# The last chunk of a four-layer kernel: own instruction lists, products shared between POOL and DVE, ranks taken one chunk earlier, and a new start of the expert stage

## Chip, cores, metric

One Trainium2 chip, one core. The metric is the device time of one execution in microseconds. Lower is better.

## What is computed

The input x has 8 sequences of 1,024 tokens with 128 features, so 8,192 tokens. Four layers follow each other, each with a residual and a layer norm after it:

```python
x = _layernorm(x + linear_attention_block(x))   # 16 heads, with its own MLP and norms
x = _layernorm(x + tanh(x @ W0 @ W1 @ W2 + bias))
x = _layernorm(x + attention_over_heads(x))     # per token: softmax over the 16 heads
x = _layernorm(x + expert(x))                   # 8 experts, each token uses the best one
```

In the third layer every token has its own 16 by 16 matrix of scores between heads. In the fourth, `idx = argmax(softmax(xf @ Wg + bg))` picks one expert of 8, and only its two matrices (with a GELU between them) count for the token.

## The kernel before

The tokens are cut into 16 chunks of 512 (4 tiles of 128). The first three layers run as a software pipeline over steps `s`: in step s the first layer works on chunk s, its MLP on chunk s-2, the tanh layer on s-3, the attention over heads on s-4 (`LAG_HEADS`), its output on s-5 (`LAG_OUT`), the gate on s-6 (`LAG_GATE`), the ranks on s-7 (`LAG_RANK`), the scatter on s-8 (`LAG_ROUTE`). Each engine has one list of calls for a step, `body(st)`, in an order written by hand; the same list is used for all 24 steps, and a call whose chunk does not exist issues nothing. `st.back()` is the step before: a call with it finishes work of the last step. Everything is synchronised by semaphores; each engine takes its instructions strictly in order.

**Attention over heads.** Per tile j of a chunk: PE makes q, k, v (`heads_qkv`), DVE multiplies q by k (`heads_qk`, L1326, 2,048 products per partition) and sums (`heads_scores`, L1338); DVE and ACT do the softmax by pairs of tiles (`softmax_top`, `softmax_sub`, `prob_exp`, `softmax_total`, `softmax_inv`). POOL multiplies the probabilities by v (`weigh`, L1666, four instructions of 512 for one tile, into `pv[j]`). PE sums each `pv[j]` by 16 transposes that accumulate in one bank (`o_sums`, L470). DVE scales (`oT_scale`, L1385), PE applies the output matrix and the residual (`s5_mm`), ACT squares, POOL takes the power -1/2 (`rsqrt_of`, L1636), ACT scales (`x4_act`).

**Routing.** PE turns the chunk (`x4T_mm`) and makes the gates (`gate_mm`). For each pair of chunks (0, 1), (2, 3), ... DVE finds the chosen expert (`choose`, five small operations, L1394 to L1404), PE counts how many tokens before each one chose the same expert (`rank_mm`), and DVE turns that into a row number (`places`, L1418 to L1430, in the middle of its list). POOL scatters the tokens by expert into a DRAM table `routed` (`scatter`, one indirect DMA per tile, L1702, 64 in all). Each expert has a region of its own.

**The table.** After the last ranks DVE works out for each of 72 slots (tiles of up to 128 tokens of one expert) its expert, its first row, and which tokens to skip: 25 operations, L1473 to L1518, some of them over 512 or 576 values per partition. It gives the slot's row number to SP (`rows_ready`) and then the rest (`skips_ready`).

**The expert stage.** 18 groups of 4 slots. SP loads 4 register values and issues 4 DMAs per group (`load_rows`, L445 and L452). PE turns the rows (`yT_mm`), applies the first matrix (`layer1`), turns the GELU's result (`hT_mm`), applies the second (`layer2`); DVE copies between them, takes statistics (L1544, L1548) and works out the inverse root itself by three Newton steps of three small operations each (`result_scale`, L1558 to L1577); ACT scales into `result` (L1135), and POOL scatters each tile to the output by an indirect DMA (`store`, L1715, 72 in all). PE's order for a group is `layer1(g)`, `yT_mm(g+1)`, `layer2(g-1)`, `hT_mm(g)`. PE begins when `skips_ready` is set.

## Time and profile before

| | us |
|---|---|
| median of 3 runs | 731.39 (730.39 to 731.93) |
| the profiled execution | 728.87 |
| its span, first to last instruction | 727.1 |
| busy in the span | PE 609.9, DVE 588.2, POOL 540.5, ACT 462.2 |

The profile covers one execution. Its span is the time from the first to the last instruction, and 1.8 us lie around it. Times of rows are measured from the start of the span. A row of the timeline gives start, duration, engine, line, operation, the tile written and those read, the number of instructions grouped in it, and in brackets how long the engine had been idle before and what released it. PE is the matrix engine, PEld its loads of stationary operands, DVE the vector engine, ACT the scalar engine, POOL the general one, SP the one that here only issues DMAs. The chain of waits is the chain of work that ended last, followed back from the last instruction.

### The profile page before, as it was taken

How to read it: one execution, taken by the hardware profiler on the slowest of the kernel's cores; microseconds unless marked ns; L12 is line 12 of the kernel's file. 1: busy time of each engine (PE TensorE's matmuls, PEld its weight loads, DVE VectorE, ACT ScalarE, POOL GpSimd, SP SyncE). 2: the span in 40 equal slices, each digit the busy share in tenths (PEclk: the TensorE clock that was granted, in tenths of full speed). 3: DMA queues.
4: the chain of work that ended last, by engine and by line, in shares of the span. 5: the costliest groups of instructions: out<-in, count | busy, mean ns of one | idle time of the engine just before them, and what ended most of it. 6: DMA issues, size and time to landing. Idle time of an engine off the chain costs nothing.

```text
span 727.1 us, 14496 instructions
## 1 busy us (share of the span) xinstructions
PE 609.9 (84%) x4443; PEld 521.0 (72%) x4443; DVE 588.2 (81%) x1303; ACT 462.2 (64%) x1598; POOL 540.5 (74%) x553
## 2 busy tenths in 40 slices
PE   5677799999999999999999999999865714887850
PEld 4555578988898898888889898887654613876740
DVE  5412799999999999999999999999989351798990
ACT  3357778887878878787887878878643120344330
POOL 5011277879689899998999989899998860377774
PEclk9899999999999999999999999999988865999995
DMA  6010000000010101101010100000000012233310
GB/s 189 6 58 30 30 1 29 2 30 30 1 41 5 46 2 45 32 14 45 1 46 9 37 24 9 30 2 17 8 7 16 15 39 64 72 107 96 106 50 22
DMA packets 22036, 25.72 MB, mean 35 GB/s; under 512 B 4560, under 2 KB 15275, under 8 KB 21960
## 3 DMA queue, kind: packets, MB, share of 16 engines
q1 hardware_dynamic: 16840, 14.08, 6.7%
q0 software_dynamic: 5120, 10.70, 4.5%
q8 instruction: 38, 0.62, 0.3%
q14 instruction: 38, 0.31, 0.1%
HBM read 15.68 MB, written 9.58 MB: 35 GB/s over the span
## 4 chain that ended last, share of the span: by engine, by line
PE 57%; POOL 16%; DVE 12%; issue 7%; ACT 4%; DMA 1%; SPq 0%; POOLq 0%; DVEq 0%; ACTq 0%
PE bank L466 40%; PE bank L470 18%; POOL pv L1666 9%; POOL routed L1702 3%; POOL rstd L1636 3%; DVE stats L1544 2%; DVE pv L1524 1%; DVE qk L1538 1%; DVE root_sq L1570 1%; DVE root_fix L1572 1%; POOL out L1715 1%; DVE root L1574 1%; DVE mean_var L1548 1%; ACT x L889 1%; DVE score L1338 1%
## 5 line engine op out<-in xcount | busy, mean ns | idle before, releaser
L1666 POOL TENSOR_TENSOR pv<-prob_e,v_tok 128x512 f32<-128x512 f32 x256 | 290.3, 1167 | 21.8 <-ACT prob_e L1018 21.6
L1636 POOL TENSOR_TENSOR rstd<-var_eps,minus_half 128x4 f32<-128x4 f32 x80 | 82.0, 1025 | 86.1 <-ACT var_eps L857 86.1
L1326 DVE TENSOR_TENSOR qk<-bank,q_tok 128x2048 f32<-128x2048 f32 x64 | 143.3, 2279 | 2.9 <-ACT v_tok L1008 2.9
L1338 DVE TENSOR_REDUCE score<-qk 128x256 f32<-128x2048 f32 x64 | 143.0, 2275 | 0.0
L470 PE MATMUL bank<-ident,pv 128*128 128x128 f32 x1096 | 136.8, 277 | 5.0 <-POOL pv L1666 4.2
L470 PEld LDWEIGHTS bank<-ident,pv 128*128 128x128 f32 x1096 | 124.6, 144 | 12.3 <-POOL pv L1666 6.1
L1715 POOL DMA_INDIRECT out<-pv,out_row x72 | 70.5, 979 | 48.2 <-ACT pv L1135 30.5
L1702 POOL DMA_INDIRECT routed<-x,dest x64 | 63.7, 995 | 20.1 <-issue 17.5
L466 PE MATMUL bank<-bias,ones_bf 128*128 128x512 bf16 (+2 forms) x160 | 55.2, 345 | 13.1 <-DVE oT L1385 4.6
L466 PE MATMUL bank<-x1T,w 128*128 128x512 f32 x128 | 62.2, 611 | 2.7 <-ACT x1T L972 2.7
L466 PE MATMUL bank<-w,hT 128*128 128x128 f32 x512 | 63.0, 276 | 1.1 <-ACT hT L979 1.1
L466 PEld LDWEIGHTS bank<-w,hT 128*128 128x128 f32 x512 | 59.9, 192 | 1.8 <-ACT hT L979 1.7
L1135 ACT ACTIVATE pv<-bank,shift,rstd 128x128 f32<-128x128 f32 x72 | 27.1, 456 | 44.5 <-DVE shift L1577 44.5
L466 PE MATMUL bank<-w_qkv,x3T 128*128 128x384 f32 x128 | 52.4, 491 | 0.0
L870 ACT ACTIVATE n<-bank 128x128 f32<-128x128 f32 x128 | 33.5, 277 | 27.1 <-PE bank L466 27.1
L979 ACT ACTIVATE hT<-bank,cols 128x512 f32<-128x512 f32 x64 | 43.3, 684 | 3.6 <-PE bank L466 3.6
L470 PE MATMUL bank<-ident,x 128*128 128x128 f32 x192 | 28.3, 284 | 15.7 <-ACT x L1043 8.1
L466 PEld LDWEIGHTS bank<-x1T,w 128*128 128x128 f32 x128 | 22.5, 195 | 21.8 <-issue 14.8
L466 PEld LDWEIGHTS bank<-bias,ones_bf 128*128 128x128 bf16 x160 | 16.9, 105 | 27.9 <-issue 10.8
L1126 ACT ACTIVATE qk<-bank 128x512 f32<-128x512 f32 x18 | 10.8, 598 | 39.9 <-PE bank L466 39.4
L470 PEld LDWEIGHTS bank<-ident,x 128*128 128x128 f32 x192 | 22.7, 146 | 17.1 <-ACT x L1043 8.9
L1358 DVE TENSOR_TENSOR score<-score,top 128x512 f32<-128x512 f32 x32 | 33.3, 1040 | 0.9
(244 smaller groups left out, 1431.1 us busy)
## 6 DMA issues: line engine op xcount, KB each, us to landing
y<-routed SPq DMA_DIRECT2D x72, 66.0 KB
xT<-in_L_attn_x SPq DMA_DIRECT2D x16, 256.0 KB, 2.6
x_tok<-in_x_rows SPq DMA_DIRECT2D x16, 256.0 KB, 2.9
out<-pv,out_row POOLq DMA_INDIRECT x72, 2.3
ew<-in_L_ffn_W POOLq DMA_DIRECT2D x2, 512.0 KB, 5.2
routed<-x,dest POOLq DMA_INDIRECT x64, 2.3
routed<-zero_rows SPq DMA_DIRECT2D x1, 528.0 KB, 4.2
w<-in_L_attn_W POOLq DMA_DIRECT2D x2, 256.0 KB, 3.2
```

The costliest lines, as they stand in the source:

```text
L466: return pe.matmul(out_, lhsT, rhs, start=start, stop=stop, skip_group_check=True)
L470: return pe.matmul(out_, in_, ident[:], is_transpose=True, start=start, stop=stop, skip_group_check=True)
L870: last = act.activation(x4[:, st.buf(lag, 4), j, 0:P] if k == 5 else tile(dst, j), tile(src, j), ACT.Square, accum_out=sq_sum[k][:, j:j + 1])
L979: act.activation(hT[:, f, :], h_bank[f][:], ACT.Relu, bias=col(b1_col + f)).then_inc(h_act, 1)
L1135: last = act.activation(tile(result[b], j), tile(bank[k], j), ACT.Identity, bias=shift[k][:, j:j + 1], scale=rstd[k][:, j:j + 1])
L1326: dve.tensor_tensor(qk[j % 2][:].rearrange("p (h g d) -> p h g d", h=HEADS, g=HEADS), k_view.unsqueeze(1).broadcast_to([P, HEADS, HEADS, HD]),
L1338: dve.tensor_reduce(score[:, j, :], qk[j % 2][:].rearrange("p (a d) -> p a d", d=HD), AX.X, ALU.add).then_inc(score_ready, 1)
L1358: dve.tensor_tensor(view, view, tops(two).unsqueeze(2).broadcast_to([P, 2 * HEADS, HEADS]), ALU.subtract).then_inc(below_top, 1)
L1636: pool.tensor_tensor(rstd[k][:], var_eps[k][:], minus_half[:], ALU.pow).then_inc(rstd_ready[k], 1)
L1666: last = pool.tensor_tensor(pv[j][:, part * quarter * P:(part + 1) * quarter * P] .rearrange("p (g h d) -> p g h d", g=quarter, h=HEADS), ...
L1702: pool.indirect_dma_start(routed, bass.IndirectOffsetOnAxis(ap=dest[c // 2 % 2][:, at:at + 1], axis=0), x4[:, b, j, :], None).then_inc(sca ...
L1715: pool.indirect_dma_start(out_d, bass.IndirectOffsetOnAxis(ap=out_row[b][:, j:j + 1], axis=0), tile(result[b], j), None, bounds_check=n_ou ...
```

## The change

- **Ranks** are taken from `LAG_GATE`: the groups are now chunk 0 alone, (1, 2), (3, 4), ..., (13, 14), and chunk 15 alone. `rank_mm` moves to the end of PE's list, `places(st.back())` to the place behind `heads_scores(st.back(), 3)` and ahead of `elu_k(st.back())` in DVE's.
- **s5_mm** is split: `s5_residual` (the bias and the turned residual) is issued ahead of the wait for `oT_ready`.
- **Own lists** for the steps from `LAST_HEADS` = 19 on. In step 19 PE makes q, k, v of three tiles before the sums. In step 20 DVE multiplies all of tile 3 and half of tile 2 of the last chunk (`last_weigh`, reading v from its PSUM bank); POOL does tiles 0, 1 and the other half of 2, then scatters.
- **Idle products** (`keep_busy(n)`: n products of 128x128 by 128x512 in fp32 whose result nobody reads): 3 in step 20 between the sums of tiles 1 and 3, 3 behind its `s5_mm`, 6 and 4 ahead of the expert stage.
- **The table**: 71 slots; the number of tiles by a shift in place of a comparison with 64 starts; first slot and count packed into one number, so that one wide product and one wide sum stand for two of each; the row numbers and weights are given out ahead of the rest.
- **The expert stage**: groups of 2, 3, 16 times 4, and 2 slots (19 in place of 18). SP loads the row numbers of three groups and PE the weight numbers of three groups ahead. PE runs `layer2(0)` before `layer1(1)`. For groups 0 and 1 POOL takes the power -1/2 (`early_root`) in place of DVE's Newton steps.

The diff, cut to its core:

```diff
-LAG_IN, ..., LAG_GATE, LAG_RANK, LAG_ROUTE = 0, 2, 3, 4, 5, 6, 7, 8
+LAG_IN, ..., LAG_GATE, LAG_ROUTE = 0, 2, 3, 4, 5, 6, 8
-SLOTS = 72
-GROUPS = SLOTS // TILES
+SLOTS = 71
+GROUP_TILES = [2, 3] + 16 * [TILES] + [2]
+GROUPS = len(GROUP_TILES)
+AHEAD = 3
+def ranked_pair(c, chunks):
+    if c % 2 and c != chunks - 1:
+        return None
+    return (c + 1) // 2, range(TILES if c == 0 else 0, TILES if c % 2 else PAIR)
...
             sp.wait_ge(rows_ready, 1)
+            rows_at = [row_numbers(g) for g in range(AHEAD)]
             for i in range(4):
                 sp.wait_ge(scattered[i], 16 * TILES * chunks // 4)
...
             def kv_sums(st):
-                if first and st.chunk(LAG_RANK) >= 1:
-                    pe.wait_ge(rank_read, st.batch(LAG_RANK) + 1)
+                if first and st.chunk(LAG_GATE) >= 0:
+                    pe.wait_ge(rank_read, st.chunk(LAG_GATE) // 2 + 1)
...
+            def keep_busy(n):
+                for _ in range(n):
+                    mm(bank[1][:], ident[:], hT[:, 0, :], True, True)
+            st = Step(LAST_HEADS, chunks)
+            x3T_mm(st.back())
+            x4T_mm(st)
+            for j in range(3):
+                heads_qkv(st, j)
+            o_sums(st, 0)
+            o_sums(st, 1)
+            heads_qkv(st, 3)
+            invT_mm(st)
+            gate_mm(st)
+            o_sums(st, 2)
+            o_sums(st, 3)
+            s5_residual(st)
+            s5_mm(st)
+            st = Step(LAST_HEADS + 1, chunks)
+            x4T_mm(st)
+            gate_mm(st)
+            o_sums(st, 0)
+            o_sums(st, 1)
+            keep_busy(3)
+            o_sums(st, 3)
+            invT_mm(st)
+            s5_residual(st)
+            o_sums(st, 2)
+            rank_mm(st)
+            s5_mm(st)
+            keep_busy(3)
+            st = Step(LAST_HEADS + 2, chunks)
+            x4T_mm(st)
+            gate_mm(st)
+            rank_mm(st)
...
-            pe.wait_ge(skips_ready, 1)
+            pe.wait_ge(rank_read, chunks // 2 + 1)
+            keep_busy(6)
+            pe.wait_ge(table_step, WEIGHTS_STEP)
+            for g in range(AHEAD):
+                weight_numbers(g)
+            keep_busy(4)
             yT_mm(0)
-            for g in range(GROUPS):
+            layer1(0)
+            yT_mm(1)
+            hT_mm(0)
+            layer2(0)
+            layer1(1)
+            yT_mm(2)
+            hT_mm(1)
+            for g in range(2, GROUPS):
```

DVE's list behind step 19:

```diff
+            st = Step(LAST_HEADS + 1, chunks)
+            heads_qk(st.back(), 3)
+            heads_scores(st.back(), 2)
+            heads_scores(st.back(), 3)
+            softmax_top(st.back(), 1)
+            softmax_sub(st.back(), 1)
+            softmax_total(st.back(), 0)
+            softmax_inv(st.back(), 0)
+            last_weigh(3, (0, 1, 2, 3))
+            softmax_total(st.back(), 1)
+            softmax_inv(st.back(), 1)
+            last_weigh(2, (2, 3))
+            choose(st)
+            oT_scale(st)
+            places(st)
```

POOL's list behind step 19, and its expert stage:

```diff
+            st = Step(LAST_HEADS + 1, chunks)
+            weigh(st.back(), 2, LAG_HEADS, (0, 1), last_part=1)
+            scatter(st)
+            scatter(Step(LAST_HEADS + 2, chunks), (0, 1))
+            rsqrt_of(st, 5, LAG_OUT)
+            scatter(Step(LAST_HEADS + 2, chunks), (2, 3))
+            scatter(Step(LAST_HEADS + 3, chunks))
+            scatter(Step(LAST_HEADS + 4, chunks))
...
+            early_root(0)
+            store(0)
+            early_root(1)
+            for g in range(1, GROUPS):
                 store(g)
```

## Rows read from the trace of the kernel before

**Rows 1.** Busy time by stretch, in the loop (window, its length, then each engine)

```profile
400.00:440.00 40.00, 40.00 (x285) 33.54 (x286) 38.20 (x62) 33.16 (x114) 35.99 (x36) 1.00 0.09 31
```

**Rows 2.** Timeline, POOL: first and last of its 72 stores

```profile
627.88 0.99 POOL L1715 DMA_INDIRECT out<-pv,out_row  x1 [26.54 <-ACT pv L1135]
...
719.00 0.98 POOL L1715 DMA_INDIRECT out<-pv,out_row  x1 [0.30 <-issue]
```

**Rows 3.** Chain of waits, from the last products to the last scatter (start, length, what)

```profile
567.11 8.94 POOL pv L1666 x8
...
591.05 1.35 POOL routed L1702
...
600.38 2.30 DMA routed<-x,dest
```

**Rows 4.** Timeline, one loop step: DVE's elu_k and the sums that need it

```profile
384.19 0.68 DVE L1247 SCALAR_TENSOR_TENSOR k_tok<-bank,exp_k 128x512 f32<-128x512 f32 x1
...
386.83 1.05 PE L466 MATMUL bank<-v_one,k_tok 128*128 128x129 f32 x8
```

**Rows 5.** Timeline, step 19: DVE's second products, choose, softmax_sub, POOL's products

```profile
545.56 2.29 DVE L1326 TENSOR_TENSOR qk<-bank,q_tok 128x2048 f32<-128x2048 f32 x1 [2.91 <-ACT v_tok L1008]
...
552.87 0.21 DVE L1394 TENSOR_REDUCE gate_top<-gates 128x8 f32<-128x64 f32 x1
...
554.03 0.68 DVE L1358 TENSOR_TENSOR score<-score,top 128x512 f32<-128x512 f32 x1
...
555.46 4.49 POOL L1666 TENSOR_TENSOR pv<-prob_e,v_tok 128x512 f32<-128x512 f32 x4 [1.26 <-ACT prob_e L1018]
```

**Rows 6.** Timeline, PE: step 20, and three products of 512 columns in the loop

```profile
374.54 2.74 PE L466 MATMUL bank<-x1T,w 128*128 128x512 f32 x6
...
562.58 1.11 PE L470 MATMUL bank<-ident,x 128*128 128x128 f32 x4 [4.04 <-ACT x L1043]
...
564.47 3.65 PE L470 MATMUL bank<-ident,pv 128*128 128x128 f32 x16 [0.78 <-ACT x4T L1050]
...
571.65 1.97 PE L470 MATMUL bank<-ident,pv 128*128 128x128 f32 x16 [1.15 <-POOL pv L1666]
...
586.07 1.86 PE L466 MATMUL bank<-wg,x4T 128*128 128x8 f32 x8
```

**Rows 7.** Timeline, from the last oT_scale to the last places

```profile
578.15 0.69 DVE L1385 TENSOR_TENSOR oT<-bank,inv_totalT 128x512 f32<-128x512 f32 x1 [8.94 <-PE bank L470]
...
582.40 1.04 POOL L1636 TENSOR_TENSOR rstd<-var_eps,minus_half 128x4 f32<-128x4 f32 x1 [1.34 <-ACT var_eps L857]
...
590.03 0.23 DVE L1418 TENSOR_TENSOR bank<-bank,base 128x64 f32<-128x64 f32 x1 [0.59 <-PE bank L466]
```

**Rows 8.** Timeline, DVE's table: first operation, a wide one, the row numbers

```profile
590.69 0.15 DVE L1473 TENSOR_TENSOR count<-base,region 128x8 f32<-128x8 f32 x1
...
595.97 0.75 DVE L1497 TENSOR_TENSOR pv<-pv,first_slot 128x576 f32<-128x576 f32 x1
...
599.12 0.27 DVE L1510 TENSOR_TENSOR slot_row<-slot_base,row 128x72 int32<-128x72 f32 x1
```

**Rows 9.** Chain of waits, SP: first and last transfer of group 0

```profile
604.59 0.36 SPq L452
...
606.83 1.95 DMA y<-routed
```

**Rows 10.** Timeline, expert stage: first turn, and one group's statistics and shift

```profile
608.91 1.09 PE L470 MATMUL bank<-ident,y 128*128 128x128 f32 x4 [18.92 <-DMA y<-routed]
...
626.13 0.88 DVE L1544 BATCH_NORM_STATS2 stats<-bank 128x6 f32<-128x128 f32 x4
...
630.29 0.16 DVE L1577 SCALAR_TENSOR_TENSOR shift<-mean_var,rstd 128x4 f32<-128x4 f32 x1
```

**Rows 11.** Timeline, step 18: softmax_sub beside POOL's products

```profile
506.24 4.95 POOL L1666 TENSOR_TENSOR pv<-prob_e,v_tok 128x512 f32<-128x512 f32 x4
...
508.44 1.72 DVE L1358 TENSOR_TENSOR score<-score,top 128x512 f32<-128x512 f32 x1
```

More of the change, by code:

```diff
@@ L38 @@
 PAIR = 2 * TILES
-SLOTS = 72
-GROUPS = SLOTS // TILES
+SLOTS = 71
+GROUP_TILES = [2, 3] + 16 * [TILES] + [2]
+GROUPS = len(GROUP_TILES)
+AHEAD = 3
+GROUP_FIRST = [sum(GROUP_TILES[:g]) for g in range(GROUPS)]
 SKIP = 65536.0
+COUNT_BITS = 14
+COUNT_ROOM = 1 << COUNT_BITS
 class Step:
@@ L669, in o_sums @@
                     return
-                st.wait(pe, pv_ready, LAG_OUT, per=TILES, short=TILES - 1 - j)
+                if st.chunk(LAG_OUT) == chunks - 1 and j >= 2:
+                    pe.wait_ge(pv_by_dve, TILES - j)
+                if st.chunk(LAG_OUT) < chunks - 1 or j < TILES - 1:
+                    st.wait(pe, pv_ready, LAG_OUT, per=TILES, short=TILES - 1 - j)
                 if j == 0:
@@ L684, in invT_mm, with s5_residual @@
                 turn4(bank[5], inv_by_feature).then_inc(invT_psum, 1)
+            def s5_residual(st):
+                if not st.runs(LAG_OUT):
+                    return
+                st.after(pe, (h_act, LAG_MLP, 0, FF, 3), (q_ready, LAG_IN, 1), (normed[5], LAG_OUT, 1))
+                mm(bank[2][:], ones_bf[:, 0:P], row3_by_tile("bout"), start=True)
+                turn4(bank[2], x3T[st.buf(LAG_OUT)], start=False)
             def s5_mm(st):
@@ L741, in body @@
                 linear_attn(st)
-                rank_mm(st)
                 o_sums(st, 1)
@@ L787, in _, with turn_tiles @@
+            keep_busy(3)
+            st = Step(LAST_HEADS + 2, chunks)
+            x4T_mm(st)
+            gate_mm(st)
+            rank_mm(st)
             w_at = {}
+            def turn_tiles(out_, in_, g, start):
+                for j in range(GROUP_TILES[g]):
+                    last = turn(tile(out_, j), tile(in_, j), start=start and j == 0)
+                return last
             def yT_mm(g):
-                pe.wait_ge(y_in[g % Y_BUFS], 16 * TILES * (g // Y_BUFS + 1))
+                pe.wait_ge(y_in[g % Y_BUFS], 16 * through(g, Y_BUFS))
@@ L1459, in body, with last_weigh @@
                 heads_qk(st, 2)
-            for st in steps(chunks):
+            def last_weigh(j, parts):
+                st = Step(LAST_HEADS, chunks)
+                st.wait(dve, exp_ready, LAG_HEADS, per=2)
+                st.wait(dve, o_psum, LAG_HEADS, per=TILES, short=TILES - 1 - j, before=1)
+                g = slice(parts[0] * HEADS // 4, (parts[-1] + 1) * HEADS // 4)
+                shape = [P, g.stop - g.start, HEADS, HD]
+                p_view = prob_e[:, j, :].rearrange("p (h g) -> p g h", g=HEADS)[:, g, :]
+                v_view = qkv_bank[j][:, P:3 * P].rearrange("p (g w) -> p g w", g=HEADS)[:, g, HD:]
+                dve.tensor_tensor(pv[j][:, g.start * P:g.stop * P].rearrange("p (g h d) -> p g h d", h=HEADS, d=HD),
+                                  p_view.unsqueeze(3).broadcast_to(shape), v_view.unsqueeze(2).broadcast_to(shape),
+                                  ALU.mult).then_inc(pv_by_dve, 1)
+            for st in steps(chunks)[:LAST_HEADS + 1]:
                 body(st)
@@ L1689, in body, with scatter @@
                 weigh(st, 1, LAG_HEADS, (2, 3))
-            def scatter(st):
+            def scatter(st, tiles_of_chunk=range(TILES)):
                 if not st.runs(LAG_ROUTE):
@@ L1713, in store @@
                 pool.wait_ge(out_row_ready, g + 1)
-                for j in range(TILES):
+                for j in range(GROUP_TILES[g]):
                     pool.indirect_dma_start(
```

325 lines of the change are left out of this document (193 added, 132 removed).

## The prediction, made before the changed kernel was run

> **What bounds the kernel now.** Three views, in this order: the windows by stretch, the chain of waits, then the timeline around the places that the chain names. In the loop PE is busy all the time, 40.00 of 40.00 us, and DVE 38.20 [rows 1]; nothing of the change takes work from PE there. Behind the loop the reader should look at POOL. Its 72 output stores run from 627.88 to 719.00 without a gap, (719.00 - 627.88) / 71 = 1.283 us each [rows 2]. So from 627.88 on the end is fixed: it moves only with the first store, or with what keeps POOL from storing without a gap. Ahead of that lies one serial passage: the last products on POOL end at 576.05, the last ranks allow the last eight scatters from 591.05, the last of them starts at 600.38 and has landed at 602.68 [rows 3], and the first turn of the expert stage starts at 608.91 [rows 10]. Between 576 and 628 no engine is the bound; latencies are. The change rebuilds just this passage.
>
> **Loop, costed at nothing.** places moves ahead of elu_k. It takes 590.69 - 590.03 = 0.66 us [rows 7, 8], and rank_mm, now the last call of PE's step, may keep DVE some 0.4 us more. PE's sums need elu_k's result, which is ready at 384.87 and used at 386.83 [rows 4]: 1.96 us of cover, 1.1 used up. choose moves to the other step of the pair (554.03 - 552.87 = 1.16 us [rows 5]) and places leaves that step, +0.5 us on a DVE with 1.8 idle in 40 [rows 1]. If the cover is gone, each of 8 pairs pays the excess. Chunk 0 alone costs one set more, in the same cover. I take 0, and 0 to +2 us for the range.
>
> **Step 19.** DVE waited 2.91 us for the q, k, v of tile 1 [rows 5], since PE did 32 turns first. Now PE makes them first. DVE comes to it 0.7 us late (0.5 from choose, places), so the second products start about 543.4 in place of 545.56, choose falls away here (1.16 us), and softmax_sub ends about 551.3. POOL, which waited 1.26 us for ACT's exponential, is then bound by its scatters, which end at 555.46 - 1.26 = 554.2 [rows 5]: its products start 1.05 us earlier, at 554.4. s5_mm of this step is 3 to 4 us earlier, so the power that POOL takes behind its first tile waits for nothing.
>
> **The last products.** POOL: tile 0 (4.49 [rows 5]) to 558.9, a power of 1.04 [rows 7] to 559.9, tile 1 to 564.4, half of tile 2 (2.25) to about 567.0, as the second pair's exponential comes about 564.7. DVE's products of tile 3 are 2,048 with v read from PSUM; the nearest row is qk, of the same size and also with one operand in PSUM, 2.29 us [rows 5], as x4 of 512 on POOL take 4.49. So tile 3 is ready at about 567.3 and half of tile 2 (1.15) at 569.4, 6.6 us before the 576.05 of before [rows 3]. Bounds for DVE's part: 2.3 from the qk row, 4.5 from POOL's.
>
> The subtraction of 512 took 1.72 us beside POOL's products, which took 4.95 [rows 11], against 0.68 for the same operation elsewhere [rows 5]. The Trainium skill, SBUF - State Buffer, Who interferes with whom, says that a DVE instruction with two SBUF inputs locks out, or is locked out by, a POOL instruction that reads SBUF, and that one with a single SBUF input is not. By that rule last_weigh, with v in PSUM, keeps its 2.3 us, and the trace agrees for qk. If it were locked, each part would wait for a POOL piece of 1.12 us, 2.2 us in all, and the sum would stay, since PE is later.
>
> **PE becomes the bound.** That gain is mostly not collected. PE wakes for the turn of the chunk before: 559.9 plus ACT's 1.2 is 561.1, 1.5 us earlier than 562.58 [rows 6]. It is then at half clock (1.2 GHz in place of 2.4): 16 turns take 3.65 us at 564.47 and 1.97 at 571.65 [rows 6], and before it was at full clock some 5.6 us after it woke. So: gates from 562.9 to 564.8 (half clock, 1.86 [rows 6]); sums of tile 0 half at each clock, to 567.6; tile 1 (1.75, the pace within 1.97) to 569.35; three idle products, 2.74 [rows 6], to 572.1; tile 3 to 573.85; the turn of the inverse totals and the residual, 1.1 (8 turns at 0.11 and a bias), to 574.95; tile 2 to 576.75. Before, oT_scale could start at 578.15 [rows 7]; now about 576.8. The idle products stand in the path here, 2.7 us.
>
> **From oT_scale to the count.** Before 590.69 - 578.15 = 12.5 us [rows 7, 8]. Off it: the residual, already done, 0.65; the gates at full clock, as the idle products behind s5_mm shorten PE's pause, 0.85 (bounds 0 and 0.93, half of 1.86 [rows 6]); 4 tiles in place of 8, 0.2. On it: POOL issues two scatters ahead of the power (1.33 each, (600.38 - 591.05) / 7 [rows 3]), and they wait for places, which stands behind oT_scale; the power comes 0.75 late. 11.6 us, count at 588.4, 2.3 us earlier.
>
> **Table, scatters, loads.** Before, count to row numbers took 599.12 + 0.27 - 590.69 = 8.7 us [rows 8]. Two wide operations (0.7 each at their pace, from 0.75 [rows 8]) become three small ones of 0.2; one wide product and one wide sum go; two integer steps come. 6.6 us: row numbers at 595.0. The last eight scatters no longer wait together: four were ready, four follow at 590.0, and the last lands at 593.9 + 2.3 = 596.2 [rows 3], in place of 602.7. So the scatters are no longer last: the table and SP are. SP took 604.59 - 602.68 = 1.91 us for 4 register values and its first issue [rows 3, 9]; 9 values are about 3.2 (bounds 1.9 and 4.3), so it issues at 598.2. Four transfers took 608.91 - 604.59 = 4.3 us to PE's start, 0.75 per issue [rows 9, 10]; two take 2.85. First turn at 601.3, 7.6 us earlier. PE needs six and four idle products and 9 register values before it: 588.4, six products half of them at half clock 7.5, values 2, four products 3.7, in all 601.6; just hidden. If all ten ran at half clock (1.83 each), 608.7.
>
> **The first groups.** Before, first turn to first store took 627.88 - 608.91 = 19.0 us, with PE at half clock for most of it. Group 0 with two tiles: turn and copy 0.85, layer1 and GELU 1.4, turn and copy 1.4 (behind the copy of group 1), layer2 0.65, statistics and var_eps 0.9 (all estimates at half of the four-tile rows, and at full clock), POOL's power 1.05 [rows 7], shift 0.2, ACT 0.8, and a start of POOL's DMA 0.8 as before between ACT's last tile and 627.88: store at about 609. Group 1 goes the same way behind it, about 615.9. Group 2 is the first with a Newton chain: DVE is the queue, its statistics start at about 615.45, the shift comes 630.29 + 0.16 - 626.13 = 4.3 us later [rows 10], ACT needs 1.5, its stores start at 621.7. POOL has been idle between. From there it has 66 stores at 1.283 and DVE's cadence of 4.9 per group is below POOL's 5.13: the last store starts at 621.7 + 65 x 1.283 = 705.1, against 719.00 [rows 2]. **Gain 13.9 us.** The 71st slot's absence is in it (1.3).
>
> **Sum.** 727.1 - 13.9 = 713.2 of span, 728.87 - 13.9 = 715.0 for an execution like the profiled one. That one is 2.5 us under the median of the runs (731.39); on the median's scale 717.5.
>
> **Rivals.** (a) The idle products hurt: PE is at half clock for all ten ahead of the expert stage, and for more of step 20. Up to +1.8 in step 20 and up to +7 at the first turn; I price it +5, 722.5. For it: at 562.58 to 568 PE was at half clock. Against: before, PE was at full clock 5.6 us after it woke in step 20, and the six products start 13 us ahead of the first turn. 0.18. (b) PE is at full clock from the start of step 20, SP's values cost little, the power finds POOL free: -2, -1, -0.75: 713.7. 0.16. (c) The start of the expert stage: DVE waits for POOL's power twice, and the cadence of groups 1 to 3 is worse than my walk: +4, 721.5. 0.10. (d) The small groups don't do what they are for: POOL is fed without a gap only from group 3, and the 5 early slots buy nothing (5 x 1.283): 724. 0.05. (e) Slower: the loop. DVE stands at places until rank_psum comes, with elu_k, the key sums, softmax_sub and everything behind it queued; if the 1.1 us, choose's 0.5 and one lock of softmax_sub against POOL (1.0, [rows 11]) all landed on PE, 8 pairs x 2.6 = 21 us: 738. It decides from 1.75 us per pair. Against: the cover of 1.96 us. 0.03.
>
> **The numbers.** Forecast 717.5 with 0.48. The range holds it, (b), (a) and (c): 712.5 to 723.5. 0.2% is 1.5 us, about what a measurement of this kernel can tell from no change. Only (e) and an unforeseen loss reach there: faster 0.95, same 0.02, slower 0.03.
>
> **What would show it.** Right: last products about 569, oT_scale at 576 to 577 with PE busy in front of it; count at 588 to 589; row numbers 6.6 us later; the last scatter landed before SP issues; first turn at 601 to 602; stores without a gap from about 621.7, the last at 705. In the loop PE stays busy all the time, as in [rows 1]. Wrong: a wait of PE at the key sums in the loop; PE still in idle products when the first rows are in; gaps in POOL's stores behind group 2.

## The result and the profile after

The changed kernel takes 723.85 us (median of 17 runs, 720.24 to 726.74), the kernel before in the same series 729.98 us (17 runs, 725.97 to 732.06): a ratio of 0.992, 95% interval [0.9903, 0.9938], 6.1 us faster. 717.5 us was forecast, with a range of 712.5 to 723.5, so the time lies just above the range; the direction was right, and less than half of the forecast gain of 13.9 us came. (717.5 was counted from a median of 731.39; in this series the kernel before took 1.4 us less.) The profiled execution took 723.63 us with a span of 721.7 us; the last store starts at 713.35 in place of 719.00.

First the windows by stretch of the changed kernel (window, its length, then busy time of PE, PE's loads, DVE, ACT, POOL, then the granted clock, DMA share, GB/s):

```profile
400.00:440.00 40.00, 40.00 (x296) 34.06 (x296) 37.27 (x66) 33.03 (x115) 35.88 (x36) 1.00 0.10 34
600.00:608.00 8.00, 6.30 (x8) 2.67 (x9) 0.00 (x0) 0.00 (x0) 0.00 (x0) 0.57 0.35 77
608.00:620.00 12.00, 9.14 (x75) 7.56 (x74) 6.03 (x22) 2.28 (x5) 3.26 (x4) 1.00 0.34 78
```

The first line answers to [rows 1]: PE is busy all the time, so the moved ranks cost the loop nothing. The second and third show the two sides of the idle products: full clock from 608 on, and 6.30 us of PE's time just ahead of it. The same last stretch in the kernel before ran at half clock:

```profile
608.00:620.00 12.00, 9.75 (x48) 8.58 (x49) 2.83 (x5) 1.19 (x2) 0.00 (x0) 0.50 0.29 72
```

PE's timeline from step 20 to the first turn (start, length, engine, line, operation, count, idle time before and its releaser), beside [rows 6]:

```profile
562.04 1.12 PE L510 MATMUL bank<-ident,x 128*128 128x128 f32 x4 [7.55 <-ACT x L1153]
...
565.60 5.88 PE L510 MATMUL bank<-ident,pv 128*128 128x128 f32 x32
571.32 2.74 PE L506 MATMUL bank<-hT,ident 128*128 128x512 f32 x6
573.89 1.91 PE L510 MATMUL bank<-ident,pv 128*128 128x128 f32 x16
...
576.73 1.91 PE L510 MATMUL bank<-ident,pv 128*128 128x128 f32 x16
...
586.25 1.04 PE L506 MATMUL bank<-wg,x4T 128*128 128x8 f32 x8
...
589.66 7.54 PE L506 MATMUL bank<-hT,ident 128*128 128x512 f32 x12 [0.68 <-DVE base L1551]
601.70 6.64 PE L506 MATMUL bank<-hT,ident 128*128 128x512 f32 x8 [4.49 <-issue]
608.17 0.38 PE L510 MATMUL bank<-ident,y 128*128 128x128 f32 x2
```

Two things to see. From 565.60 to 578.6 PE doesn't pause, so TensorE and not the products ends last there. And four idle products (x8: each is two records) take 6.64 us behind a pause of 4.49 us in which PE reads register values: they run at half clock, and the first turn stands behind them. The granted clock had fallen within 600 to 601, in the pause.

DVE's timeline, beside [rows 5, 7, 8]:

```profile
562.81 3.01 DVE L1484 TENSOR_TENSOR score<-score,top 128x512 f32<-128x512 f32 x1
...
566.72 2.23 DVE L1601 TENSOR_TENSOR pv<-prob_e,bank 128x2048 f32<-128x2048 f32 x1
...
569.84 1.16 DVE L1601 TENSOR_TENSOR pv<-prob_e,bank 128x1024 f32<-128x1024 f32 x1
...
578.73 0.69 DVE L1511 TENSOR_TENSOR oT<-bank,inv_totalT 128x512 f32<-128x512 f32 x1 [6.58 <-PE bank L510]
...
589.59 0.16 DVE L1635 TENSOR_TENSOR count<-base,region 128x8 f32<-128x8 f32 x1
...
596.02 0.23 DVE L1678 TENSOR_TENSOR slot_row<-slot_base,row 128x71 int32<-128x71 f32 x1
```

The last products are ready at 569.84 + 1.16 = 571.0 (576.05 before), yet oT_scale starts at 578.73 (578.15 before). From there to the row numbers 3.7 us are won: 17.5 us against 21.2.

POOL's timeline, beside [rows 2, 3]: first products of step 19, last scatter, the first store, group 2's first store (from here on no gap), the last store:

```profile
555.34 4.47 POOL L1849 TENSOR_TENSOR pv<-prob_e,v_tok 128x512 f32<-128x512 f32 x4
...
595.69 0.96 POOL L1885 DMA_INDIRECT routed<-x,dest  x1 [0.30 <-issue]
...
615.82 1.03 POOL L1906 DMA_INDIRECT out<-pv,out_row  x1 [1.85 <-ACT pv L1258]
...
629.75 0.96 POOL L1906 DMA_INDIRECT out<-pv,out_row  x1 [2.74 <-ACT pv L1258]
...
713.35 0.97 POOL L1906 DMA_INDIRECT out<-pv,out_row  x1 [0.30 <-issue]
```

The row numbers are there at 596.25, about when the last scatter is issued, and still the first turn comes 11.9 us behind them; before it was 9.5 us (608.91 - 599.39). To see why, the rows of the register loads, first SP's and PE's of the kernel before, then of the changed one (count, then shortest, median and longest in ns):

```profile
L445 SPq TENSOR_LOAD <-slot_row x18: 293/302/512, 602.8 to 683.5; - x18
L798 PEldq TENSOR_LOAD <-slot_w x18: 329/375/517, 608.9 to 694.7; - x18
```

```profile
L481 SPq TENSOR_LOAD <-slot_row x19: 473/873/1007, 596.3 to 680.0; - x19
L892 PEldq TENSOR_LOAD <-slot_w x19: 536/1003/1164, 596.4 to 691.1; - x19
```

The same load of four numbers became nearly three times as long. Ahead of its first transfer SP makes three of them, of 2, 3 and 4 numbers, which take 0.69, 0.68 and 0.87 us; the kernel before made one, of 0.51 us. SP's first transfer, in its timeline, starts 5.4 us behind the row numbers:

```profile
601.70 4.51 SPq L491 DMA_DIRECT2D y<-routed  x9
```

**How the runs are compared.** Where the loop's code is the same, POOL's first products of step 19 still start anywhere from 555.3 to 559.3 in the profiled executions; in the one of e12, at 559.26, the granted clock of the first 50 us was 0.80, in the changed kernel's, at 555.34, it was 0.90 (windows). So intervals tell more than end times here: P to O (those products to the last oT_scale), O to C (to count), C to T (to the first turn of the expert stage), T to L (to the last store), each from starts in the timeline, in us. P to O itself differs by up to 1.5 us in the nine kernels with the same code there. Each row's intervals are from one profiled execution. The medians are from five series, each with the kernel before beside it (729.98 to 731.17 in the median), so the ratio compares better than the median. Of the edits of the changed kernel only e9, e13 and e14 have a ratio whose interval lies clear of the changed kernel's; the others' overlap with it, and what they show rests on the intervals in the timeline.

| kernel | P to O | O to C | C to T | T to L | P to L | median us | ratio to before |
|---|---|---|---|---|---|---|---|
| before | 22.7 | 12.5 | 18.2 | 110.1 | 163.5 | 729.98 | |
| changed | 23.4 | 10.9 | 18.6 | 105.2 | 158.0 | 723.85 | 0.992 [0.9903, 0.9938] |
| e1 | 24.1 | 10.9 | 14.6 | 107.3 | 156.9 | 723.46 | 0.991 [0.9879, 0.9942] |
| e2 | 22.5 | 11.7 | 14.8 | 106.6 | 155.6 | 723.49 | 0.9914 [0.9887, 0.9941] |
| e3 | 22.9 | 11.3 | 17.8 | 104.5 | 156.5 | 723.3 | 0.9903 [0.9868, 0.9937] |
| e4 | 23.0 | 11.3 | 11.8 | 109.4 | 155.4 | 722.0 | 0.9913 [0.988, 0.9945] |
| e5 | 21.5 | 10.9 | 18.5 | 105.2 | 156.1 | 721.91 | 0.9897 [0.9858, 0.9936] |
| e6 | 24.1 | 12.1 | 18.3 | 105.1 | 159.6 | 724.63 | 0.9932 [0.9908, 0.9957] |
| e7 | 24.1 | 10.9 | 13.8 | 104.1 | 152.9 | 721.31 | 0.9891 [0.9854, 0.9928] |
| e8 | 23.0 | 12.6 | 17.5 | 105.1 | 158.1 | 723.85 | 0.9921 [0.9898, 0.9945] |
| e9 | 20.4 | 11.7 | 13.0 | 104.8 | 149.8 | 716.1 | 0.9819 [0.9789, 0.9849] |
| e10 | 24.0 | 10.9 | 13.9 | 107.0 | 155.7 | 720.72 | 0.9876 [0.9839, 0.9914] |
| e11 | 22.7 | 12.5 | 19.7 | 106.5 | 161.5 | 727.3 | 0.9966 [0.9947, 0.9985] |
| e12 | 24.1 | 10.9 | 13.9 | 105.7 | 154.4 | 722.72 | 0.9894 [0.9863, 0.9926] |
| e13 | 22.3 | 13.7 | 13.0 | 105.5 | 154.6 | 720.42 | 0.9859 [0.9822, 0.9895] |
| e14 | 20.4 | 11.7 | 11.9 | 106.6 | 150.5 | 718.63 | 0.9853 [0.9814, 0.9892] |

The changed kernel against the one before is then: +0.7, -1.7, +0.4, -4.9, in all -5.5 us.

### The profile page after: what moved, and what is told of

Same layout as the page of the kernel before. It is cut to its first block, busy times and chain, and to the rows that moved or that the text cites. A ratio compares the mean times of both kernels' runs of the same rounds, so it can differ in the third digit from the quotient of the medians.

```text
span 721.7 us, 14535 instructions
## 1 busy us (share of the span) xinstructions
PE 622.8 (86%) x4467; PEld 524.3 (73%) x4467; DVE 587.3 (81%) x1309; ACT 463.4 (64%) x1598; POOL 534.2 (74%) x547
## 4 chain that ended last, share of the span: by engine, by line
PE 59%; POOL 17%; DVE 9%; issue 9%; ACT 4%; DMA 0%; POOLq 0%; SPq 0%; DVEq 0%; ACTq 0%
PE bank L506 41%; PE bank L510 18%; POOL pv L1849 9%; POOL routed L1885 4%; POOL rstd L1819 3%; DVE stats L1715 1%; DVE pv L1694 1%; DVE qk L1709 1%; DVE root_sq L1747 1%; DVE root_fix L1749 1%; POOL out L1906 1%; DVE root L1751 1%; ACT n L980 1%; DVE mean_var L1719 1%; POOL x_tok L1833 1%
## 5 line engine op out<-in xcount | busy, mean ns | idle before, releaser
L1849 POOL TENSOR_TENSOR pv<-prob_e,v_tok 128x512 f32<-128x512 f32 x250 | 283.3, 1167 | 20.5 <-ACT prob_e L1128 20.3
L510 PE MATMUL bank<-ident,pv 128*128 128x128 f32 x1095 | 135.0, 276 | 2.1 <-POOL pv L1849 2.1
L1906 POOL DMA_INDIRECT out<-pv,out_row x71 | 69.1, 974 | 29.0 <-issue 18.3
L1885 POOL DMA_INDIRECT routed<-x,dest x64 | 64.2, 1003 | 23.9 <-issue 17.4
L506 PE MATMUL bank<-x1T,w 128*128 128x512 f32 x128 | 60.5, 597 | 3.3 <-ACT x1T L1082 2.7
L1249 ACT ACTIVATE qk<-bank 128x512 f32<-128x512 f32 (+2 forms) x19 | 10.9, 571 | 42.9 <-PE bank L506 42.9
L506 PEld LDWEIGHTS bank<-x1T,w 128*128 128x128 f32 x128 | 21.9, 190 | 21.4 <-issue 12.6
L1484 DVE TENSOR_TENSOR score<-score,top 128x512 f32<-128x512 f32 x32 | 31.3, 977 | 0.9
```

What stands on the lines that cost most here:

```text
L506: return pe.matmul(out_, lhsT, rhs, start=start, stop=stop, skip_group_check=True)
L510: return pe.matmul(out_, in_, ident[:], is_transpose=True, start=start, stop=stop, skip_group_check=True)
L1484: dve.tensor_tensor(view, view, tops(two).unsqueeze(2).broadcast_to([P, 2 * HEADS, HEADS]), ALU.subtract).then_inc(below_top, 1)
L1849: last = pool.tensor_tensor(pv[j][:, part * quarter * P:(part + 1) * quarter * P] .rearrange("p (g h d) -> p g h d", g=quarter, h=HEADS), ...
L1885: pool.indirect_dma_start(routed, bass.IndirectOffsetOnAxis(ap=dest[(c + 1) // 2 % 2][:, at:at + 1], axis=0), x4[:, b, j, :], None).then_i ...
L1906: pool.indirect_dma_start(out_d, bass.IndirectOffsetOnAxis(ap=out_row[b][:, j:j + 1], axis=0), tile(result[b], j), None, bounds_check=n_ou ...
```

## The experiments

My theory after the result: the idle products and the register loads stand in the path twice, in front of tile 3's sums and in front of the first turn. The main rival: they pay for themselves by the clock. Edits are of the changed kernel where nothing else is said.

**e1, no four products ahead of the first turn.**

```
             for g in range(AHEAD):
                 weight_numbers(g)
-            keep_busy(4)
```

> The four idle products behind the weight numbers are dropped. Theory A, they stand in the path: in the changed kernel the rows of group 0 were issued at 601.70 and 602.27 and a transfer took about 2.3 us, so they were in near 604.6, while the four products ran 601.70 to 608.17; the first turn starts at 604.6 and the time falls by 3.6 us against the changed kernel (723.9 to about 720.3). Theory B, they pay for themselves: without them TensorE stays at 1.2 GHz into the first groups, as in the kernel before, where it was at half clock from 608.91 to 620; the first turn is 3.6 us earlier, but the walk from first turn to the first store of group 2 (21.6 us) grows by 3 us or more and the time moves by less than 1 us.

PE's timeline, the first turn:

```profile
606.70 0.69 PE L510 MATMUL bank<-ident,y 128*128 128x128 f32 x2 [6.69 <-DMA y<-routed]
```

Both happened. C to T fell by 3.9 us and PE now waits for the rows, but two turns took 0.69 us in place of 0.38 (half clock) and T to L grew by 2.1 us. Net 1.8 us behind the count.

**e2, none of the ten.** `keep_busy(6)` goes too.

> All ten idle products ahead of the expert stage are dropped. Theory A: the first turn at 604.6 as without the four alone, since the numbers are ready only at 596.2 and their loads take 5 us; the time is that of the kernel without the four, 3.6 us under the changed kernel. Theory B: the clock matters; TensorE is then at half clock for the whole of groups 0 to 2, the walk to group 2's first store grows from 21.6 by 4 to 6 us, and the kernel is as slow as the changed one or up to 2 us slower.

C to T 14.8, T to L 106.6: 2.4 us less than the changed kernel behind the count, 0.6 less than e1. Theory A's gain was too large (part goes to the clock), theory B's loss doesn't come. As they were placed, the ten products cost more than they gave in these executions; the medians, 723.49 and 723.85 us, show only that they gained nothing.

**e3, aligned numbers.**

```
-        slot_row = sb("slot_row", [P, SLOTS], I32)
-        slot_w = sb("slot_w", [P, SLOTS], I32)
+        slot_row = sb("slot_row", [P, 3 + SLOTS], I32)[:, 3:]
+        slot_w = sb("slot_w", [P, 3 + SLOTS], I32)[:, 3:]
```

> slot_row and slot_w start three numbers into buffers of 74, so that groups 2 to 17 start on a multiple of 16 bytes; groups 0 and 1 don't. Theory A, the loads of four numbers became slower (SP 0.30 to 0.87 us, TensorE 0.33 to 1.00 us) because their addresses are no multiple of 16 bytes: the loads of groups 2 to 17 are back at 0.30 and 0.33 us, those of groups 0 and 1 stay at 0.68 and 0.73 us, SP's first transfer starts 0.57 us and the first turn 0.65 us earlier, and the time falls by 0.6 us, or up to 1.3 us where TensorE's waits of 0.65 to 1.24 us for the numbers of groups 2 to 5 also shorten the way. Theory B, it is something else (the number of slots, what else runs): 0.87 and 1.00 us stay, and so does the time.

The rows of the loads:

```profile
L481 SPq TENSOR_LOAD <-slot_row x19: 295/304/678, 596.3 to 678.5; - x19
L892 PEldq TENSOR_LOAD <-slot_w x19: 327/347/780, 596.4 to 689.6; - x19
```

873 and 1003 ns are 304 and 347 ns again: it is the address. C to T fell by 0.8 us and T to L by 0.7, so 1.5 us, near the larger of the two values that I gave (1.3). But PE still paused for 4.28 us and the four products still took 6.52: the address is the smaller part of what the register values cost ahead of the first turn.

**e4, one group's numbers ahead.** `AHEAD = 1` in place of 3.

> Only group 0's numbers are loaded ahead (AHEAD = 1), the idle products stay. SP then reads 2 numbers in place of 9: its first transfer starts as soon as the last scatter is in, about 598.2, 3.5 us earlier. TensorE: 597.2 + 1.3 for its 2 numbers, then the four products, 6.6 us at half clock or 3.7 at full. Theory A (the loads and the products both stand in the path): first turn at 598.5 + 6.6 = 605.1, or 602.2 if the shorter pause keeps the full clock; the time falls by 3 us, or by 6. Against it (theory C): the numbers of groups 1 and 2 are read later in the path anyway, 3 numbers for 1.5 us and 4 for 2 us on TensorE between the first groups, so that the gain at the first turn is given back by 1 to 3 us and the net is between 0 and -3 us.

```profile
597.79 3.69 PE L506 MATMUL bank<-hT,ident 128*128 128x512 f32 x8 [1.06 <-DVE skip L1686]
601.32 0.38 PE L510 MATMUL bank<-ident,y 128*128 128x128 f32 x2
```

With a pause of 1.06 us in front, the same four products take 3.69 us in place of 6.64: full clock. The first turn comes at 601.32, which is where the prediction had it. And still only 2.6 us are won behind the count, because T to L grows by 4.3: the first turn wasn't what fed the stores; the loads of groups 1 and 2, misaligned, now stand between the groups. PE pauses for 1.22 and 1.78 us at them, and behind the second TensorE is at half clock once more (granted 0.50 from 614 to 616):

```profile
607.68 0.46 PE L506 MATMUL bank<-eb_rows,ones_bf 128*128 x3 [1.22 <-issue]
...
611.88 0.58 PE L506 MATMUL bank<-eb_rows,ones_bf 128*128 x4 [1.78 <-issue]
```

Theory C, at 4.3 us instead of its 1 to 3.

**e5, no products in front of tile 3's sums.**

```
             o_sums(st, 1)
-            keep_busy(3)
             o_sums(st, 3)
```

> The three idle products between the sums of tile 1 and tile 3 in step 20 are dropped; everything else is the changed kernel. Intervals are taken from the start of POOL's products of tile 0, so that differences of the loop stay out. Theory A, TensorE is the bound between 562 and 578 and the three stand in its path: oT_scale comes 23.4 - 2.7 = 20.7 us behind that start, since the products of tile 3 (ready 13.6 us behind it) and the half of tile 2 (15.7) are waiting by then; all behind it moves by 2.7 us and the time falls by 2.7. Theory B, they keep up the clock: without them TensorE goes back to 1.2 GHz, the turns of tiles 3 and 2 take 3.7 us each in place of 1.9 and oT_scale is no earlier or up to 1 us later.

P to O is 21.5 us here and 20.4 in e9 and e14, which have the same edit, 20.8 in the mean; the nine kernels that keep the products and the changed order of sums (changed, e1 to e4, e6, e7, e10, e12) have 22.5 to 24.1, 23.6 in the mean. The three cost 2.8 us in the mean, their whole 2.74: theory A. (Within either set P to O differs by 1.1 to 1.5 us, so the last tenths mean nothing.) The turns didn't fall back to half clock, PE had no pause there.

**e6, no products behind s5_mm.**

```
             s5_mm(st)
-            keep_busy(3)
```

> The three idle products behind s5_mm in step 20 are dropped. They lie beside ACT's and POOL's statistics, so they cost nothing by themselves. Theory A, they keep the clock: without them TensorE pauses from 580.6 to 584.9 and the gates run at half clock, 1.86 us in place of 1.04, and oT_scale to count grows from 10.9 to 11.7 us; the time rises by 0.8. Theory B, the pause is too short or the clock would fall anyway: the interval stays at 10.9 within 0.2 us.

The gates took 1.86 us in place of 1.04 and O to C 12.1 in place of 10.9: 1.3 us, more than 0.8. Nothing waits behind these three products, so they cost nothing. But what they pay isn't the same in every execution. With the three in place the gates took 1.04 us in the changed kernel, e1, e7, e10 and e12, but 1.46 in e3 and e4 and 1.86 in e2, whose code is the same up to there, and O to C was 10.9, 11.3 and 11.7. Against 11.7 they save 0.5 us: the turn ahead of the gates took 0.66 us there and 1.11 in e6.

**e7, even groups.** `GROUP_TILES = 17 * [TILES] + [3]`, `AHEAD = 2`.

> 17 groups of 4 tiles and one of 3 in place of 2, 3, 16 times 4, 2; AHEAD = 2, so that 8 numbers are loaded ahead (9 before); all group offsets are then multiples of 16 bytes. Theory A, the small first groups buy nothing: what made the kernel before take 19.0 us from the first turn to the first store was mostly TensorE's half clock, and at full clock four tiles take about 14 us; first turn at about 606.5, first store at 620.5 to 622.5, from there 71 stores at 1.277 without a gap, the last at 710 to 712 against 713.35: the time falls by 1 to 3 us. Theory B, they buy what they were put in for: the first store comes 19 us behind the first turn or stores have gaps in the first groups, the last store is at 716 or later, and the time rises by 2.5 us or more.

PE ahead of the first turn, and POOL from where it stores without a gap:

```profile
602.05 3.70 PE L506 MATMUL bank<-hT,ident 128*128 128x512 f32 x8 [2.13 <-issue]
...
605.73 0.42 PEld L510 LDWEIGHTS bank<-ident,y 128*128 128x128 f32 x4 [0.81 <-DMA y<-routed]
605.73 0.66 PE L510 MATMUL bank<-ident,y 128*128 128x128 f32 x4
```

```profile
625.53 1.03 POOL L1906 DMA_INDIRECT out<-pv,out_row  x1 [2.54 <-ACT pv L1258]
...
709.87 0.97 POOL L1906 DMA_INDIRECT out<-pv,out_row  x1 [0.30 <-issue]
```

P to L 152.9 against 158.0: 5.1 us, more than theory A hoped for (1 to 3); by the ratios, 0.9891 against 0.992, it is 2.1 us, with overlapping intervals. 4.8 of the 5.1 is C to T: with 8 aligned numbers in two loads PE pauses for 2.13 us in place of 4.49 with 9 in three, the four products behind so short a pause run at full clock, and the first turn waits for the rows only, 0.81 us. T to L is 1.0 us shorter. The last store lies at the near end of theory A's 710 to 712, though P was 1.7 us later. But the way there was another than I wrote: the first store came at 617.05, 4 us early, and POOL then waited between groups 0 and 1; only from 625.53 on is there no gap.

**e8, all products by POOL.** last_weigh's two calls go, POOL gets `weigh(st.back(), 2, LAG_HEADS)` and the same for 3, and tile 2's sums come ahead of tile 3's.

> POOL makes all products of the last chunk again (tile 2 whole, then tile 3); DVE's two parts are dropped and the sums of tile 2 come ahead of those of tile 3; the idle products stay. Theory A, the 3/8 that DVE took are worth nothing as the changed kernel stands, since TensorE ends last there: POOL's products end 1.3 us of waiting and 4 x 4.48 + 1.04 = 20.3 us behind their start (15.7 in the changed kernel), TensorE then does tile 3's turns, and oT_scale comes 22.3 to 23.4 us behind the start (23.4 now); POOL's next four scatters are 6.5 us later and push the power by about 0.6 us; time within 1 us of the changed kernel. Theory B, they are worth what POOL loses: oT_scale 2 to 5 us later and the time up by as much.

P to L 158.1 against 158.0, P to O 23.0 against 23.4. O to C is 1.7 us longer: 0.9, since POOL's scatters now stand ahead of the power, and 0.8, since the gates ran at half clock (1.85 us). C to T is 1.1 us shorter: the four idle products took 5.39 us in place of 6.64. As the changed kernel stands, DVE's 3/8 of the products buy nothing: theory A.

**e9, the parts together.** e7 with:

```
             o_sums(st, 1)
-            keep_busy(3)
             o_sums(st, 3)
...
-            rows_at = [row_numbers(g) for g in range(AHEAD)]
+            rows_at = [row_numbers(0)]
...
-                load_rows(g, rows_at[g] if g < AHEAD else row_numbers(g))
+                load_rows(g, rows_at[g] if g < 1 else row_numbers(g))
...
-            keep_busy(4)
+            keep_busy(2)
```

> The even groups of e7 with the three idle products of e5 dropped, SP reading only group 0's numbers ahead (TensorE both groups'), and two idle products in place of four behind them. From the start of POOL's products of step 19 to the last store it was 158.0 us in the changed kernel, 156.1 in e5 and 152.9 in e7. Theory A, the parts add: 1.9 us at oT_scale; at the first turn SP issues some 1.4 us earlier (4 numbers in place of 8), the first turn comes 12.4 us behind the count (13.8 in e7), with TensorE still at full clock since its pause is as short as in e7; the interval is 152.9 - 1.9 - 1.4 = 149.6, the time 3.3 us under e7's and about 6 under the changed kernel's. Theory B, what is gained at the first turn is given back, since group 1's numbers are now read between the transfers of group 0 and 1, and DVE and not the first turn sets when the stores run without a gap: 151 to 152.

```profile
598.26 1.98 PE L506 MATMUL bank<-hT,ident 128*128 128x512 f32 x4 [1.94 <-issue]
600.99 0.66 PE L510 MATMUL bank<-ident,y 128*128 128x128 f32 x4 [0.75 <-DMA y<-routed]
```

```profile
621.50 1.03 POOL L1905 DMA_INDIRECT out<-pv,out_row  x1 [2.54 <-ACT pv L1257]
...
705.78 0.97 POOL L1905 DMA_INDIRECT out<-pv,out_row  x1 [0.30 <-issue]
```

149.8 where 149.6 was expected. That the total fits so well is in part luck: against e7, P to O fell by 3.7 us and C to T by 0.8, where 1.9 and 1.4 were expected, and O to C grew by 0.8 and T to L by 0.7, where nothing was. The 0.8 are the gates, at half clock here though three idle products and a pause of 1.64 us stood ahead of the chunk's turn just as in the changed kernel:

```profile
578.12 2.74 PE L506 MATMUL bank<-hT,ident 128*128 128x512 f32 x6
582.50 0.66 PE L510 MATMUL bank<-ident,x 128*128 128x128 f32 x4 [1.64 <-ACT x L1152]
...
583.89 1.85 PE L506 MATMUL bank<-wg,x4T 128*128 128x8 f32 x8
```

716.1 us, ratio 0.9819 [0.9789, 0.9849], against 0.992 for the change: it beats both kernels. Its last store is at 705.78; the prediction had 705.1 for the change.

**e10, Newton's chain for all groups**, on e7: early_root and its branch in result_scale go.

> The even groups of e7, but with the Newton chain on DVE for groups 0 and 1 too, in place of POOL's power. In e7 var_eps to shift took 1.32 us in group 0 (613.21 to 614.53); the chain takes about 4.3 us from statistics to shift against 2.7. Theory A, POOL's roots of the first two groups are worth something: the first store 1.5 to 2 us later, DVE is busier in the first groups, and the interval from products to last store is 1.5 to 3 us longer than e7's 152.9. Theory B, the first groups are held by TensorE's and DVE's order and not by the root (in e7 POOL made group 1's root only behind four stores, 0.8 us late, and DVE waited 1.86 us for it): the interval stays within 0.7 us of 152.9 or falls.

2.9 us longer than e7, nearly all of it in T to L. POOL's power for the first two groups is a part of the change that earns its place: theory A. With the chain PE's pauses were longer and it was at half clock again for group 2's turn at 619.00 (1.06 us), so that the 2.9 us hold some of the clock's price too.

**e11, the kernel before with idle products only.**

```
+            for _ in range(6):
+                mm(bank[1][:], ident[:], hT[:, 0, :], True, True)
             pe.wait_ge(skips_ready, 1)
+            for _ in range(8):
+                mm(bank[1][:], ident[:], hT[:, 0, :], True, True)
             yT_mm(0)
```

> The kernel before with 6 idle products behind the last ranks and 8 more behind the table (skips_ready, about 600.4) and nothing else changed. The eight end before the rows of group 0 are in (608.9) in any case: 8 x 0.92 us at full clock is 607.8, 14.6 us at half would be 615. Theory A, TensorE's clock is what made the first groups slow: at full clock the interval from first turn to first store falls from 19.0 us to 14 to 15, the last store comes 4 to 5 us earlier and the kernel before gains 4 to 5 us from this alone, most of what the whole change gives. Theory B, the pause between the six and the eight drops the clock, the eight run at half clock up to 614, the first turn is 5 us late and what full clock then gives back is as much: within 1 us of the kernel before. Theory C, full clock doesn't shorten the way, since DVE and ACT hold it: at most 1.5 us.

```profile
600.92 10.06 PE L466 MATMUL bank<-hT,ident 128*128 128x512 f32 x16 [3.82 <-DVE skip L1522]
610.82 0.60 PE L470 MATMUL bank<-ident,y 128*128 128x128 f32 x4
```

```profile
626.19 0.99 POOL L1719 DMA_INDIRECT out<-pv,out_row  x1 [24.45 <-ACT pv L1139]
...
717.30 0.98 POOL L1719 DMA_INDIRECT out<-pv,out_row  x1 [0.30 <-issue]
```

First turn to first store is 15.4 us in place of 19.0: full clock is worth 3.6 us there, a little under A's 4 to 5. But the pause of 3.82 us ahead of the eight dropped the clock, they took 10.06 us in place of 7.4, and the first turn came 1.5 us later (B's mechanism, at a third of its price). Net 2.1 us; ratio 0.9966 [0.9947, 0.9985].

**e12, even groups without the ten products**, on e7.

> The even groups of e7 without the ten idle products ahead of the expert stage. In e7 the first turn came 13.8 us behind the count and the last store 104.1 us behind the first turn. Theory A, the clock decides: the first turn is no earlier than 13.5 us behind the count (the rows set it), TensorE is at half clock for the first two groups, and first turn to last store grows by 3 to 5 us (with small first groups it grew by 1.3 us); the time rises by 3 to 5 us. Theory B, DVE's queue hides the half clock: it rises by less than 1.5 us.

C to T 13.9, as in e7; T to L +1.5 us. Where they don't stand in the path the ten products are worth 1.5 us: at the edge of theory B, far from A. Half clock costs less than I thought; that this is so because copies and statistics of the first groups are not PE's is an argument, no run tests it.

**e13, e9 with all products by POOL.**

> e9 (even groups, no idle products in front of tile 3, fewer ahead of the expert stage) with all products of the last chunk on POOL, as in e8. Theory A, the 3/8 by DVE was worth nothing only because the idle products held TensorE: now POOL's last product ends 20.2 us behind the start of its products (as in e8), oT_scale comes 22.3 to 22.9 us behind it against 20.4 in e9, and the interval from products to last store is 2 to 3 us over e9's 149.8. Theory B, DVE's share buys nothing here either, as something behind oT_scale (POOL's scatters, the power, the statistics) ends later in any case: within 0.7 us of 149.8.

```profile
578.75 1.97 PE L510 MATMUL bank<-ident,pv 128*128 128x128 f32 x16 [0.61 <-POOL pv L1842]
```

Now PE waits for POOL. P to L is 154.6 against 149.8, 4.8 us more than e9 and more than theory A said: 1.9 at oT_scale, and 2.1 in O to C, 1.6 of it since POOL's last product ends 20.2 us behind P (13.5 in e9) and the scatters behind it stand in front of the power, the rest since the turn ahead of the gates was at half clock (1.12 us in place of 0.66). The other 0.7 is T to L, with the first turn at half clock (1.06 us in place of 0.66). So DVE's share is worth up to 4.8 us, but only once the idle products are out of its way; by the ratios, 0.9859 against 0.9819, it is 2.9 us, with intervals that overlap.

**e14, e9 with the small groups**, `[2, 3] + 16 * [TILES] + [2]` and e3's shift.

> e9 with the groups of 2, 3, 16 times 4, 2 tiles of the changed kernel, and slot_row and slot_w shifted so that all groups but the first two are on multiples of 16 bytes; 2 and 3 numbers are then read ahead by TensorE, 2 by SP. Theory A, group sizes buy nothing by themselves: the interval from products to last store is within 1 us of e9's 149.8. Theory B, with the loads cheap the small first groups give what they were put in for (two transfers before the first turn, short first operations): 1.5 us or more under 149.8. Theory C, they cost: 5 early slots in two groups need as many waits as 8, and the interval is 1.5 us or more over it.

The first turn is 1.1 us earlier and T to L 1.8 us longer: 150.5 against 149.8. Theory A; the group sizes buy nothing by themselves.

## Why the prediction was right in kind and wrong in size

Along the prediction's own steps, forecast against measured, for the 8.2 us by which the last store was later than forecast (713.35 against 705.1):

- **Loop at nothing:** right, PE busy 40.00 of 40.00.
- **Step 19 and the start of POOL's products:** 554.4, measured 555.34, +0.9. There was no wait for the exponential, as forecast.
- **The last products, DVE's 2.3 us:** 2.23 us and 1.16 us. last_weigh kept its pace beside POOL, while the subtraction with two SBUF operands took 3.01 us (562.81), so that the products were ready at 571.0, not 569.4 (0.9 of the 1.6 us is the later start). The Trainium skill, SBUF - State Buffer, Who interferes with whom, sets the two apart in just this way; the trace agrees.
- **PE becomes the bound:** right in kind. From the products' start to oT_scale 22.4 us were forecast and 23.4 measured, +1.0: PE was at half clock some 8 us from its wake (562.04) and not 5.6; the window holds the rise. (The 5.6 was read too short: the kernel before was granted 0.57 in 568 to 569, so its clock rose some 6.3 us behind its wake at 562.58.)

```profile
568.00:572.00 4.00, 4.00 (x24) 3.70 (x23) 3.83 (x9) 0.63 (x1) 3.22 (x4) 0.74 0.09 31
```

  That the three idle products stand in the path for 2.7 us was forecast and is what e5 shows (2.8).
- **oT_scale to count:** 11.6, measured 10.9, -0.7; e6 shows that the second three products are worth 1.3 us of it, 0.5 in executions like e2's.
- **Count to row numbers:** 6.6, measured 6.7. Right.
- **Row numbers to first turn:** 6.3, measured 11.9, **+5.6. This is the step that failed.** It said for PE "9 register values before it: ... values 2, four products 3.7, in all 601.6; just hidden". The values held PE until 601.70, 5.4 us behind the row numbers, not 2, and SP's took 5.4 and not 3.2, outside its bounds of 1.9 and 4.3: I scaled from a group of four that is read as one aligned load [rows 3, 9]: 1.3 us for five more values, 0.26 each, and nothing for the loads themselves. These were three loads, and the two further ones took 0.68 and 0.87 us; the last, off a multiple of 16 bytes, is 0.6 of that, by e3. In the pause that the values made in PE the granted clock fell, and four products took 6.6 us. So it is rival (a) in part (the six products ran at half clock for only some of their 7.54 us, as forecast), by way of the loads; it was priced at +5 and given 0.18. e4 has the step as forecast, first turn at 601.32.
- **First turn to group 2's first store:** 20.4, measured 21.6, +1.2. e3 has 20.8: the excess is mostly the misaligned loads between the groups.
- **66 stores at 1.283:** 83.4 for 65 intervals, measured 83.6, +0.2.

The sum is 0.9 + 1.0 - 0.7 + 0.1 + 5.6 + 1.2 + 0.2 = 8.3 us. A second error didn't show in the sum. The small groups were taken for the source of the gain of the first groups; by e14 against e9 and by e7 they give nothing. What shortened the first groups is TensorE's clock (1.5 us in e12 against e7, 3.6 in e11) and POOL's roots (2.9 in e10, some of it clock), and one store less takes off 1.3.

Where the expected gain went, then: most of it was given back in front of the first turn by filler work behind a pause that the register loads made, and the gain of the last products was covered by filler too. e9 removes both and is 7.7 us under the changed kernel by the medians, 7.4 by the ratios.

Not tried: whether e9 without its first six products would be faster still, and why P to O differs by up to 1.5 us where the code is the same; in the timelines it goes with how long PE stays at half clock behind its wake (the 32 turns took 5.01 us in e2, 5.88 in the changed kernel, 6.57 in e7). Where the clock rose early for the turns it had fallen again by the gates, in e2, and in part in e3 and e4, and the cause of that is open too.

## What to carry to other kernels

Filler for TensorE's clock is free only where something else surely ends later; put it beside a wait for another engine, never between the last input and the first use, and size it by the half-clock price. What it gives differs between executions of one code, so look at more than one. Before reading register values ahead, look at how long a load is by its address and count: keep table slices at one size and on multiples of 16 bytes, and read ahead no more than the first transfer needs, once the loads that then stand between the groups are short (e9; in e4 they weren't, and 4.3 us went back). And when several parts of a change meet in one passage, price each with the others taken away: DVE's share was worth 0 in the changed kernel and up to 4.8 us in e9.

## What was new about the hardware

A register load of four numbers from SBUF took 0.30 us on SP where the slice began on a multiple of 16 bytes and 0.87 us where it didn't (e3 against the changed kernel), on TensorE's queue 0.35 against 1.00. The shortest of the changed kernel on SP, its last, two numbers, took 0.47. The first load on SP was longer, 0.51 us with four aligned numbers in e7 and in the kernel before. The Trainium skill, Runtime: NRT & Kernel Launch, Instruction fetch mechanics, gives some 200 ns per register even in bulk, on a page whose loads come from HBM. The misaligned loads from SBUF, at 218 and 251 ns per register, are near that; the aligned ones, at 75, aren't, and for them the measurement decides.

TensorE's granted clock held through pauses of 1.06, 1.94 and 2.13 us (e4, e9, e7: products of two records in 0.92 to 0.99 us, granted 1.00) and had fallen to half behind pauses of 3.82, 4.28 and 4.49 us (e11, e3, the changed kernel), each time with 6.9 to 8.2 us of idle products in front. The last pause alone doesn't settle it: behind three idle products, a pause of 1.64 to 1.67 us, a turn of 0.66 and a pause of 0.69, the gates ran at full clock in the changed kernel (1.04 us) and at half in e2, e9 and e14 (1.85 to 1.86).
